# Gate and scan layers: half of a norm moved to VectorE, a weight copy moved to GpSimd, and a choice begun at other places

### Which function is being tuned?

```python
x = x + 0.5 * mlp(layernorm(x))        # layer 1
x = x + attention(layernorm(x))        # layer 2
x = x + 0.5 * mlp(layernorm(x))        # layer 3, the "gate layer" here
x = x + 0.5 * experts(layernorm(x))    # layer 4
x = x + scan(layernorm(x))             # layer 5, the "scan layer" here
x = x + 0.5 * experts(layernorm(x))    # layer 6

def mlp(x):                            # M = 64, INNER = 16
    s = x @ Win + bin_
    h = relu(s[..., None] * W1 + b1)
    return (einsum('btmh,mh->btm', h, W2) + b2) @ Wout + bout

def experts(x):                        # 8 experts, k = 128 of 512 tokens each
    probs = softmax(x @ gate_w.T)
    g, m = top_k(probs.transpose(0, 2, 1), k)
    out_tok = g[..., None] * (gelu(x[batch, m] @ w1) @ w2)
    return zeros.at[batch, m].add(out_tok)
```

### What was edited?

In the gate layer the second norm's second batch is applied by VectorE (four `tensor_scalar`), behind the hidden channels of `head`, with a semaphore of its own; ScalarE keeps the first batch. The high parts of the weights are copied by GpSimd, ahead of the subtraction, after its norm operations. In the turn CHOOSE the scores of the first half are turned by TensorE after the fourth of eight channel groups, no longer ahead of all. In the scan layer the probabilities are turned ahead of the output products, no longer at the end of the turn, and VectorE does the fill and the first 9 pieces in the turn CHOOSE, 3 more in the next one (before: fill and 9 pieces in the next one).

```diff
+    def ready(self, eng, i, b):
+        if self.shared:
+            eng.wait_ge(self.late_done if b else self.xhat_done, i + 1)
+        else:
+            eng.wait_ge(self.xhat_done, i * W + b + 1)
...
+    def apply_late(self, dve, i):
+        dve.wait_ge(self.rstd_done, i + 1)
+        for c in range(C):
+            s = self.nc.vector.tensor_scalar(
+                self.xhat[1][:, c * D:(c + 1) * D], self.xres[:, i * W + 1, c * D:(c + 1) * D],
+                self.mv[:, C + c, 0:1], self.rstd[:, C + c:C + c + 1], ALU.subtract, ALU.mult)
+        s.then_inc(self.late_done, 1)
     def apply(self, act, i):
         act.wait_ge(self.shift_done, i + 1)
-        for b in range(W):
+        for b in range(1 if self.shared else W):
...
 # gate layer, TensorE
                     for j in range(HT):
+                        if not qkv and (i, j) == (CHOOSE, made):
+                            pe.wait_ge(first.copied, 1)
+                            pe.wait_ge(s_read, CHOOSE * W + W)
+                            first.turn_scores(pe, s_ps[0])
...
                 def turn_gate(ahead, head, middle, tail):
-                    if middle == CHOOSE:
-                        pe.wait_ge(first.copied, 1)
-                        pe.wait_ge(s_read, CHOOSE * W + W)
-                        first.turn_scores(pe, s_ps[0])
                     if middle is not None:
                         channels(middle)
 # gate layer, ScalarE
-                    if not qkv and ahead is not None:
-                        for x in range(ahead * PER, (ahead + 1) * PER):
-                            act.wait_ge(raw_in[x % RING], x // RING * 16 + 16)
-                            a.activation(parts_of(x)[0], raw[x % RING][:], ACT.Copy).then_inc(hi_done, 1)
 # gate layer, GpSimd
                             hi, lo = parts_of(x)
+                            pool.wait_ge(raw_in[x % RING], x // RING * 16 + 16)
+                            g.tensor_copy(hi, raw[x % RING][:]).then_inc(hi_done, 1)
                             pool.wait_ge(hi_done, x + 1)
                             g.tensor_tensor(lo, raw[x % RING][:], hi.bitcast(F32), ALU.subtract).then_inc(lo_done, 1)
 # gate layer, VectorE
                     if not qkv and head is not None:
                         hidden(head, *range(W))
+                    if not qkv and middle is not None:
+                        after(dve, xt2_full, middle * W)
+                        after(dve, xn_out[1], middle * 16)
+                        norm2.apply_late(dve, middle)
                     if not qkv and head == CHOOSE:
                         gate.copy(dve, first)
 # scan layer, TensorE
+                    if middle == CHOOSE:
+                        first.turn_probs(pe, pick_ps)
                     if tail is not None and not is_first(tail):
                         score(tail - 1)
...
-                    if middle == CHOOSE:
-                        first.turn_probs(pe, pick_ps)
 # scan layer, VectorE
                     if middle == CHOOSE:
                         first.lessen(dve, pick_ps)
                         first.normalise(dve)
+                        first.fill(dve, pick_ps)
+                        first.pieces(dve, 0, RUSH)      # RUSH = 9
                     if middle == CHOOSE + 1:
-                        first.fill(dve, pick_ps)
-                        first.pieces(dve, 0, LAST)      # LAST = 9
+                        first.pieces(dve, RUSH, LAST)   # LAST = 12
```

More of the change, by code:

```diff
@@ L177, in __init__ @@
         self.var_done, self.rstd_done, self.shift_done = sem(name + "_var_done"), sem(name + "_rstd_done"), sem(name + "_shift_done")
-        self.xhat_done = sem(name + "_xhat_done")
+        self.xhat_done, self.late_done, self.shared = sem(name + "_xhat_done"), sem(name + "_late_done"), False
         self.dve_turn, self.pool_turn = sem(name + "_dve_turn"), sem(name + "_pool_turn")
+    def ready(self, eng, i, b):
[3 more added lines that the diff above has]
+            eng.wait_ge(self.xhat_done, i * W + b + 1)
     def statistics(self, dve, i):
@@ L190, in aggregate @@
     def aggregate(self, dve, i):
-        after(dve, self.xhat_done, i * W)
+        if self.shared:
+            after(dve, self.xhat_done, i)
+            after(dve, self.late_done, i)
+        else:
+            after(dve, self.xhat_done, i * W)
         dve.wait_ge(self.stats_done, i + 1)
@@ L457, in mlp_layer @@
         norm2 = Norm(nc, "n2", t, s, h, xres)
+        norm2.shared = not qkv
         xhat_t = [t(f"xhat_t{b}", [P, T], F32) for b in range(W)]
@@ L532, in second_norm @@
                     for b in range(W):
-                        sp.wait_ge(norm2.xhat_done, i * W + b + 1)
+                        norm2.ready(sp, i, b)
                         sp.dma_start(xn_dram[bass.ds((i * W + b) * T, T), :].rearrange("(c p) d -> p c d", p=P),
@@ L626, in turn_second @@
                     for b in range(W):
-                        pe.wait_ge(norm2.xhat_done, tail * W + b + 1)
+                        norm2.ready(pe, tail, b)
                         transpose_chunks(pe, xt2_ps[b], norm2.xhat[b], h["ident"]).then_inc(xt2_full, 1)
@@ L760, in turn @@
                         if not qkv:
-                            for b in range(W):
-                                after(act, xn_out[b], middle * 16)
+                            after(act, xn_out[0], middle * 16)
                         norm2.apply(act, middle)
@@ L1711, in scan_layer @@
         first, second = gate.first, gate.second
-        CHOOSE, LAST = TURNS - 2, 9
+        CHOOSE, RUSH, LAST = TURNS - 2, 9, 12
         xt_full, xt_read, tf_full, tf_read, u_full, lam_full, lam_done = (
```

### What did one profiled run look like?

The page is one execution under the profiler, slowest core; times in us unless marked ns, Lnnn a source line. Parts: engine busy times, 40 slices in busy tenths (PEclk is TensorE's granted clock), DMA queues, the critical chain, the costliest instruction groups (busy, mean ns, idle before and its releaser), DMA issues. The chain is left out here.

```text
span 1571.7 us, 36492 instructions
## 1 busy us (share of the span) xinstructions
PE 1401.8 (89%) x11908; PEld 945.0 (60%) x11908; DVE 1233.3 (78%) x3033; ACT 1141.6 (73%) x2379; POOL 859.8 (55%) x1140
## 2 busy tenths in 40 slices
PE   5999869999999999987987699999977739999998
PEld 2455434444444444433443599999944319999997
DVE  5777578888888888856778699777779788987776
ACT  5788527777878777785886487787847628878785
POOL 4688744444544444545462587767512117777762
PEclk9999959999999999998999699999988869999999
DMA  6122311111111111101331123222202222333322
GB/s 167 31 67 79 93 35 41 45 41 46 42 42 41 44 45 41 36 4 54 95 94 55 58 58 70 56 53 53 52 7 81 81 60 58 73 67 77 87 67 52
DMA packets 127673, 92.31 MB, mean 59 GB/s; under 512 B 18800, under 2 KB 121008, under 8 KB 127536
## 3 DMA queue, kind: packets, MB, share of 16 engines
q1 hardware_dynamic: 110128, 69.53, 15.4%
q0 software_dynamic: 17408, 20.99, 6.7%
HBM read 55.33 MB, written 35.13 MB: 58 GB/s over the span
## 5 line engine op out<-in xcount | busy, mean ns | idle before, releaser
L1010 DVE TENSOR_REDUCE negmax<-s 128x2 f32<-128x1024 f32 (+3 forms) x384 | 389.2, 1044 | 57.3 <-PE s L995 49.5
L1224 ACT ACTIVATE at_p<-at_x_ps 128x512 f32<-128x512 f32 x640 | 355.3, 596 | 100.4 <-PE at_x_ps L1108 95.9
L1466 POOL DMA_INDIRECT e_x_in<-xn,rows x256 | 268.6, 1049 | 144.1 <-issue 69.8
L1279 POOL TENSOR_SCALAR_AFFINE_SELECT at_p<-at_p 128x256 f32<-128x256 f32 (+1 forms) x448 | 190.8, 440 | 245.5 <-ACT at_p L1224 245.4
L1108 PE MATMUL at_x_ps<-qr,kr 50*128 50x512 bf16 (+3 forms) x1024 | 221.2, 304 | 20.4 <-ACT at_p L1224 11.4
L1622 DVE TENSOR_TENSOR e_hid_lo<-e_hid,e_hid_hi 128x512 fp32r<-128x512 f32 x256 | 172.3, 688 | 62.7 <-ACT e_hid_hi L1583 61.7
L989 PE MATMUL s<-kr,qr 48*128 48x512 bf16 (+3 forms) x1024 | 176.7, 310 | 7.8 <-DVE negmax L1010 6.2
L1582 ACT ACTIVATE e_hid<-e_h_ps 128x512 f32<-128x512 f32 x256 | 155.4, 607 | 32.7 <-PE e_h_ps L1510 32.6
L1124 PE MATMUL at_o_ps<-at_p,at_va 128*32 128x512 f32 (+3 forms) x2048 | 178.1, 443 | 0.0
L1108 PEld LDWEIGHTS at_x_ps<-qr,kr 50*128 50x128 bf16 x1024 | 66.5, 94 | 157.0 <-ACT at_p L1224 143.4
L1510 PE MATMUL e_h_ps<-e_x_hi,w_hi 128*128 128x256 f32 x512 | 156.8, 306 | 0.0
(11 more groups left out here) (246 smaller groups left out, 3254.8 us busy)
## 6 DMA issues: line engine op xcount, KB each, us to landing
sums<-xres SPq DMA_DIRECT2D x32, 256.0 KB, 3.1
xres<-sums SPq DMA_DIRECT2D x32, 256.0 KB
qr<-q_parts SPq DMA_DIRECT2D x128, 48.0 KB
kr<-k_parts SPq DMA_DIRECT2D x128, 48.0 KB
xres<-in_x_dram SPq DMA_DIRECT2D x8, 512.0 KB, 8.0
qr<-q_parts SPq DMA_DIRECT2D x128, 32.0 KB
xn<-m_n_xhat SPq DMA_DIRECT2D x16, 256.0 KB, 2.5
e_x_in<-xn,rows POOLq DMA_INDIRECT x256, 2.5
```

The lines of the kernel that those rows point to most:

```text
L1010: self.nc.vector.tensor_reduce(out, scored, AX.X, ALU.max, negate=True).then_inc(self.s_read, 1)
L1224: a.activation(p_sb[g % 2][:, i, :], x_ps[i % 2][:], ACT.Exp, scale=SCALE).then_inc(x_read, 1)
L1279: sel = gp.affine_select(out=part, in_=part, compare_op=ALU.is_ge, fill=0.0, base=0, pattern=[[0, n] for n in part.shape[1:-1]] + [[1, P]] ...
L1466: nc.gpsimd.indirect_dma_start(out=x_in[k][u][:], out_offset=None, in_=xn_dram, in_offset=bass.IndirectOffsetOnAxis(ap=rows[:, at:at + 1], ...
```

### What were the times without the change?

| what | value |
|---|---|
| median of 3 runs | 1574.09 us |
| profiled execution | 1573.78 us, span 1571.7 us |
| PE, DVE, ACT, POOL busy | 89%, 78%, 73%, 55% |
| gate layer, copies of the sums (L737) of five turns in a row begin at | 753.85, 769.70, 785.53, 801.37, 817.22 us |
| turn of the gate layer from 791.91 us, DVE: hidden channels (L861, x8) | 3.74 us |
| same turn, DVE: first norm applied (L224, x8) | 2.14 us |
| same turn, DVE: statistics (L187, x8), aggregates (L195, x8) | 1.64, 0.65 us |
| same turn, DVE: end of the last operation for `ahead`; next hidden channels begin at | 800.43 us; 807.75 us |
| same turn, ACT: second norm (L235, x8), high parts (L772, x2) | 3.19, 1.15 us |
| same turn, POOL: last norm operation (L214) ends at | 794.80 us |
| gate layer's tail, DVE: 26 pieces of the choice, order and tables | 859.39 to 874.75 us |

### What happened to the run time?

About level: a run takes 0.29% more time than it did.

| | before | after |
|---|---|---|
| median, 17 runs each | 1574.49 us | 1578.85 us (1577.17 to 1583.64) |
| ratio | 1 | 1.0029, 95% interval 1.0020 to 1.0037 |
| profiled execution, span | 1571.7 us | 1577.0 us |
| DVE, ACT, POOL busy | 1233.3, 1141.6, 859.8 us | 1259.9, 1121.9, 869.0 us |

What follows compares the result with a forecast made beforehand. The prediction took VectorE's gate turn, held up by GpSimd, to grow to 17.3 us; turns 7.5, CHOOSE 1, next turn 1.1, tail 3 and scan -2.2 gave +10.4 us, shaded to +8: 1582 us, range 1569 to 1592.

Steps and rivals of the forecast that it cites:

- the largest term, 7.5 us for five turns: Gate layer, steady turns: VectorE's turn becomes 17.3 us, 1.5 us more than now, so five turns give 7.5 us.
- at most 0.87 us of a turn could come back: Gate turns: ScalarE stands in the ring by 0.87 us, so four turns give back at most some 3.5 us.
- GpSimd would take 3.5 us a turn from VectorE: Gate turns: four GpSimd operations of about 1.25 us beside VectorE's `tensor_scalar` lose it 0.7 to 1.0 us each.
- the CHOOSE turn would cost about 1 us: Sixth gate turn, flowing into CHOOSE: later scores, but shorter waits of VectorE on TensorE and ScalarE; net about +1 us.
- the tail would cost 1.1 + 3.0 us: Gate layer's end: +1.07 us in the turn after CHOOSE, then +3.0 us: about 1.9 us root wait, 1.07 us norm.
- the scan layer would give back 2.2 us: Scan layer: 4.5 us of fill and pieces go into a 5.97 us wait, starting some 3.6 us earlier; about -2.2 us.
- The way to the other side: Gate and scan layers: engines hardly disturb each other, 3.5 and 2.2 us return, CHOOSE gains 2.5; 1569 us; chance of faster 0.17.
- shading by 2.4 us: Whole kernel: the sum of +10.4 us lowered to +8, since GpSimd's copy may be shorter than its subtraction.

### Why was the prediction right, and where its sizes were off?

The forecast was +8 us, 1582 us, slower with a chance of 0.64 and within 0.3% with one of 0.19. Measured was 1578.85 us against 1574.49, ratio 1.0029 (1.0020 to 1.0037): slower beyond its interval, but by 0.29%, on the border of what the forecast had called within 0.3%, and a little over half of the +8 us. The sign and the mechanism held; the largest term, 7.5 us for five turns, was two and a half times the 3.0 us measured.

**Main cause.** In the gate layer the change made VectorE's own program the ring, the chain that sets how long a turn takes. GpSimd's copies and subtractions of the weights, now right behind its norm operations, run beside VectorE's `tensor_scalar` and hold it up by 2.64 us a turn (hidden channels 4.03 instead of 3.74 us, late norm 3.46 instead of 1.11 us); with 1.1 us of added norm work the turn became 16.4 instead of 15.85 us. With the copies alone put back on ScalarE the turn was 14.85 us and the kernel 1569.4 us. With the norm alone put back the hold-up moved to the first norm (4.49 instead of 2.13 us), the turn was 15.31 us and the kernel took 1569.0 us. So with either of the two moves left out, and the rest of the change kept, the kernel is faster than before (ratio 0.9972, interval 0.9959 to 0.9984, and 0.9969, 0.9956 to 0.9981); the gate layer takes 151.6 and 150.9 us, against 153.7 before and 161.0 with both. Together they overfill VectorE. The second part of the loss is the tail, where no other work hides the late norm: with it back on ScalarE in the last two turns the kernel took 1575.1 us, 3.8 us less, and the gate layer 4.0 us less.

**That at most 0.87 us of a turn could come back** from ScalarE's lateness: about right, the bound a little low. The shortest turn, with the copies on ScalarE and half of the norm on VectorE, is 1.0 us shorter than before.

**That GpSimd would take 3.5 us a turn from VectorE, and a turn grow by 1.5 us, five turns by 7.5 us**: the mechanism was right, this size was wrong. The hold-up was 2.64 us. The forecast took all four operations of GpSimd for 1.25 us, and the copy takes 0.61 us alone; and it took 0.7 to 1.0 us lost for each, where its own rows of the first layer, 1.38 us beside two, give 0.69 us, or 2.8 us for four. The turn grew by 0.6 us and the five by 3.0 us. The term is so steep because it is a difference: 17.3 us forecast for VectorE's turn less 15.85 us, and 0.9 us off the first is more than half of it. The Trainium skill, page SBUF — State Buffer, section Who interferes with whom, says that VectorE and GpSimd share a pair of SBUF ports as an exclusive lock, held for a whole instruction, that a `tensor_scalar` in a two-port mode takes it, and that an operation with one SBUF input outside these modes does not contend. The trace agrees in both: late norm 3.46 against 1.11 us, statistics 1.63 us beside GpSimd's bias add and 1.63 us beside its subtraction. Single late norms of 1292 and 1437 ns, against 345 ns with no weights beside them, fit a wait for whole GpSimd operations; in which mode they ran, and that the ports are the reason, no run here shows by itself.

**That the CHOOSE turn would cost about 1 us**: measured -0.2 us (from one group of hidden channels to the next 21.07 us before, 20.88 us after), so the sign was off in a small term. The scores' copy came 3.7 us later behind the hidden channels (7.31 against 3.65 us), but the scores were now turned with half of the channel sums (16 of 32 matmuls, 4.57 us) ahead of them, and VectorE's two waits in the turn, for ScalarE and for TensorE, fell from 2.72 and 1.93 us to 0.48 and 0.53 us. A part is TensorE's clock, granted at 0.92 over this turn before and at 1.00 after: the turning of the scores took 1.12 us before and 0.66 us after. With the copies alone put back on ScalarE the same turn took 18.14 us, 2.9 us less than before. That kernel has the new place and half of the norm on VectorE, so the place alone is not measured; what the hold-up costs in this turn of the changed kernel is 2.7 us (20.88 less 18.14).

**That the tail would cost 1.1 + 3.0 us**: right. 1.0 us at the last add, 3.0 us more behind the last statistics (a wait of 1.96 us on GpSimd's root, forecast 1.9, and 1.1 us of norm), and 4.0 us of the gate layer came back when ScalarE did the whole norm in the last two turns.

**That the scan layer would give back 2.2 us**: its length fell by 2.0 us in the changed kernel; VectorE waits 3.32 us there before the fill, forecast 3.6. The kernel before with the scan layer's part alone gave a ratio of 0.9993 (0.9984 to 1.0002), so its gain in time is not shown beyond its interval.

**The way to the other side**, that the two engines hardly disturb each other and the time is 1569 us: it did not happen: they disturb each other by 2.64 us a turn. The number is near what the kernel takes with the copies back on ScalarE (1569.4 us), where the hold-up is all but gone.

The sum as measured in the traces: +3.0 (turns), -0.2 (CHOOSE), +4.1 (tail), +0.5 (start of the layer), -2.0 (scan), 5.4 us; the spans of the profiled pair differ by 5.3 us, and the medians of 17 runs by 4.4 us. The forecast's own sum was +10.4 us, 4.5 us of it too many for the turns; that +8 came nearer is owed to shading by 2.4 us for a shorter copy, which was a right reason with a guessed size.

### What carries over to other kernels?

Before work is moved to an idle GpSimd, look at what VectorE does at that moment: a row of `tensor_scalar` from SBUF to SBUF lost 2.64 us here beside 4.1 us of GpSimd's copies and subtractions of 128x512, while statistics lost nothing. So the copies and subtractions together cost 2.6 us a turn beside `tensor_scalar`, and the subtractions alone, placed beside the statistics, 0.5 us. Two moves that each help can hurt together when both land on the same engine: add up that engine's turn, hold-up included, and compare it with the ring. And work that hides in a pipeline's steady turns stands bare in its last ones; a wait for another engine's small result, there 1.96 us, costs whole.

### What did the runs show of the hardware that was not expected?

- The hold-up by two copies and two subtractions is nearly independent of which `tensor_scalar` stand in its way: 2.64 us with the late norm's four behind the hidden channels, 2.66 us with the first norm's eight in their place, and 2.61 us at the layer's start, where the first norm alone met them (4.75 against 2.14 us).
- GpSimd's copy of 128x512 f32 into fp32r took 0.61 us, its subtraction of the same size 1.27 us; each grew by about 0.3 us at most beside VectorE, so with these GpSimd lost far less than VectorE did. With GpSimd's root of 128x8 it is the other way round: beside the hidden channels it took 2.14 us instead of 1.64 us, and before the change the hidden channels beside it kept their 3.74 us.
- At the layer's start TensorE's first input products began 3.4 us sooner (722.08 instead of 725.47 us), since ScalarE no longer waited there for a weight transfer. Nothing came of it: seven hidden channels took 6.15 instead of 3.29 us beside one subtraction, two bias adds and a root of GpSimd, the first norm behind them 4.75 instead of 2.14 us beside its copies and subtractions, and the second group of hidden channels began at 744.00 against 743.98 us.
